# Smaller groups for the second pair's gelu, one v2 product moved up, and one copy cut in halves

### What does this kernel compute?

```python
x = x + gated_linear_attention(layernorm(x))          # D = 256, 4 heads
y = layernorm(x)
P = y @ U1                                            # 256 -> 64
H = gelu(P @ V1 + b1)                                 # 64 -> 1024, tanh form
Q = H @ U2                                            # 1024 -> 64
x = x + Q @ V2 + b2                                   # 64 -> 256
```

### What was edited?

The banks of the feed-forward part are dealt out anew. Gelu of the second pair takes its chunks in groups of 2, 2 and 4, with two banks a group, where it took 4 and 4. The product with v2 is one tile a call; tile 0's is issued between the second and the third step of the second pair's contraction, and tile 1's behind the last step. The copy of the second pair's q is made in two copies of 128 columns, and the products of tile 2 and tile 3 each wait for one of them. VectorE's `result(0)` stands ahead of these copies.

```diff
@@ -186,9 +186,20 @@
         SCORE_BANK = ((7, 5), (2, 6))
         YT_BANK = (3, 4, 7, 5)
         PROJ_BANK = (1, 0, 6, 2)
-        X2NT_BANK, P_BANK = (3, 4, 7, 5), (1, 2)
-        H_BANK = (3, 0)
-        LOW2_BANK, FF_BANK = (6, 7), (5, 2, 3, 4)
+        X2NT_BANK, P_BANK = (3, 4, 6, 5), (1, 2)
+        HIDDEN = ((4, (3, 4)), (4, (0, 1))), ((2, (3, 4)), (2, (0, 1)), (4, (5, 6)))
+        LOW2_BANK, FF_AT = (7, 2), ((7, 0), (0, 0), (3, 0), (4, 0))
+
+        def hidden_at(pair, fc):
+
+            first = 0
+            for n, ab in HIDDEN[pair]:
+                if fc < first + n:
+                    return ab, slice((fc - first) * P, (fc - first + 1) * P), first + n
+                first += n
+
+        def ff_at(j):
+            return banks[FF_AT[j][0]][:, FF_AT[j][1]:FF_AT[j][1] + D]
 
         def tile(t, m, j):
             return t[:, m, j * P:(j + 1) * P]
@@ -380,9 +391,9 @@
             def gelu(pair, fcs):
 
                 for fc in fcs:
-                    act.wait_ge(h_ps, FC * pair + (fc // 4 + 1) * 4)
-                    both = H_BANK[fc // 4]
-                    act.activation(hT[pair][:, fc, :].rearrange("p (a t) -> p a t", a=2), bank[:, both:both + 2, (fc % 4) * P:(fc % 4 + 1) * P],
+                    (a, b), c, group = hidden_at(pair, fc)
+                    act.wait_ge(h_ps, FC * pair + group)
+                    act.activation(hT[pair][:, fc, :].rearrange("p (a t) -> p a t", a=2), bank[:, a:b + 1, c],
                                    ACT.Gelu_apprx_tanh, bias=b1[:, fc:fc + 1]).then_inc(gelu_done, 1)
 
             def weight_hi(name):
@@ -634,12 +645,14 @@
 
             def second_low(pair):
                 dve.wait_ge(low2_ps, pair + 1)
-                dve.tensor_copy(qT[:, pair * PT:(pair + 1) * PT], banks[LOW2_BANK[pair]][:, 0:PT]).then_inc(qT_done, 1)
+                n = (PT, P)[pair]
+                for a in range(0, PT, n):
+                    dve.tensor_copy(qT[:, pair * PT + a:pair * PT + a + n], banks[LOW2_BANK[pair]][:, a:a + n]).then_inc(qT_done, 1)
 
             def result(j):
                 dve.wait_ge(ff_ps, j + 1)
                 dve.wait_ge(x2b_done, j + 1)
-                dve.tensor_tensor(res[:, j, :], banks[FF_BANK[j]][:, 0:D], x2b[:, j, :], ALU.add).then_inc(res_done, 1)
+                dve.tensor_tensor(res[:, j, :], ff_at(j), x2b[:, j, :], ALU.add).then_inc(res_done, 1)
 
             keys_rest()
             for m in range(MC):
@@ -666,8 +679,8 @@
             second_norm(3)
             first_low(1)
             second_low(0)
+            result(0)
             second_low(1)
-            result(0)
             result(1)
             result(2)
             result(3)
@@ -885,11 +898,12 @@
 
                 pe.wait_ge(pT_done, pair + 1)
                 for fc in fcs:
-                    if pair > 0 and fc % 4 == 0:
-                        pe.wait_ge(gelu_done, fc + 4)
+                    ab, c, _ = hidden_at(pair, fc)
+                    if pair > 0 and fc in (0, 2):
+                        pe.wait_ge(gelu_done, (4, FC)[fc // 2])
                     for i in range(2):
                         r = slice(i * RF, (i + 1) * RF)
-                        s = mm(banks[H_BANK[fc // 4] + i][:, (fc % 4) * P:(fc % 4 + 1) * P], v1[r, fc, :], pT[r, pair, :], start=True, stop=True)
+                        s = mm(banks[ab[i]][:, c], v1[r, fc, :], pT[r, pair, :], start=True, stop=True)
                     s.then_inc(h_ps, 1)
 
             def contract(pair, bs):
@@ -903,10 +917,10 @@
                     if b == 3:
                         s.then_inc(low2_ps, 1)
 
-            def finish(pair):
-                pe.wait_ge(qT_done, pair + 1)
-                for j in (2 * pair, 2 * pair + 1):
-                    mm(banks[FF_BANK[j]][:, 0:D], qT[:, j * P:(j + 1) * P], v2[:, :], start=True, stop=True).then_inc(ff_ps, 1)
+            def finish(copy, js):
+                pe.wait_ge(qT_done, copy + 1)
+                for j in js:
+                    mm(ff_at(j), qT[:, j * P:(j + 1) * P], v2[:, :], start=True, stop=True).then_inc(ff_ps, 1)
 
             def warm_up(n):
 
@@ -1005,9 +1019,12 @@
             first_rank(1)
             contract(0, (3,))
             hidden(1, range(FC))
-            contract(1, range(4))
-            finish(0)
-            finish(1)
+            contract(1, (0, 1))
+            finish(0, (0,))
+            contract(1, (2, 3))
+            finish(0, (1,))
+            finish(1, (2,))
+            finish(2, (3,))
 
 
 def chunk_rows(w):
```

### Where does the old version spend its time?

One profiled execution on the slowest core, in us unless ns is written; L12 is line 12 of the kernel. 1 busy time (PEld: TensorE's weight loads), 2 busy tenths in 40 slices (PEclk: granted clock), 3 DMA queues, 4 the chain that ended last, 5 costly groups with the idle time before them and its releaser, 6 DMA issues.

```text
span 77.5 us, 1456 instructions; the slowest of 8 cores (75.9 to 77.5 us)
## 1 busy us (share of the span) xinstructions
PE 71.1 (92%) x536; PEld 58.9 (76%) x536; DVE 45.1 (58%) x115; ACT 39.8 (51%) x98; POOL 32.2 (42%) x55
## 2 busy tenths in 40 slices
PE   4969999699999999999999999999997998998950
PEld 4937998575989878898998999889984593593520
DVE  1744849719991299897099800689978454120370
ACT  1524030597479939995700309985285049549100
POOL 5604392760019950993950003992068337000000
PEclk9999999999999999999999999999999999999998
DMA  0879999982000000000000000000000000000034
GB/s 3 223 179 210 320 277 310 319 297 85 12 0 0 0 4 0 0 0 8 8 0 0 0 0 8 0 0 0 0 0 0 0 0 0 8 0 0 0 131 140
DMA packets 3063, 4.93 MB, mean 64 GB/s; under 512 B 480, under 2 KB 1904, under 8 KB 3056
## 3 DMA queue, kind: packets, MB, share of 16 engines
q1 hardware_dynamic: 2880, 4.79, 20.9%
q10 hardware_dynamic: 176, 0.05, 0.4%
HBM read 4.31 MB, written 0.52 MB: 62 GB/s over the span
## 4 chain that ended last, share of the span: by engine, by line
PE 75%; ACT 9%; DVE 7%; issue 3%; POOL 1%; ACTq 0%; POOLq 0%
PE bank L728 11%; PE bank L914 10%; PE bank L681 5%; PE bank L816 5%; PE bank L683 5%; PE bank L682 5%; PE bank L892 4%; PE bank L774 4%; ACT hidden L385 3%; PE bank L901 3%; ACT xn_own L340 3%; PE bank L829 3%; PE bank L792 3%; PE bank L909 2%; PE bank L690 2%
## 5 line engine op out<-in xcount | busy, mean ns | idle before, releaser
L914 PE MATMUL bank<-zeros 128*128 128x128 f32 x32 | 7.8, 431 | 1.1 <-POOL zeros L250 1.1
L914 PEld LDWEIGHTS bank<-zeros 128*128 128x128 f32 x32 | 7.1, 330 | 1.7 <-POOL zeros L250 1.1
L611 DVE SCALAR_TENSOR_TENSOR gate<-bank,rrms,gate 128x128 f32<-128x128 f32 x16 | 4.5, 343 | 4.5 <-POOL rrms L313 4.4
L358 ACT ACTIVATE gate<-bank 128x512 f32<-128x512 f32 x4 | 2.4, 598 | 6.3 <-PE bank L683 6.3
L367 ACT ACTIVATE hidden<-bank 128x128 f32<-128x128 f32 x16 | 4.2, 287 | 2.3 <-PE bank L829 2.3
L269 POOL TENSOR_TENSOR wv_lo<-wv,wv_hi 128x1024 fp32r<-128x1024 f32 x1 | 2.9, 2853 | 5.8 <-ACT wv_hi L390 5.8
L385 ACT ACTIVATE soft<-bank,pack 128x256 f32<-128x256 f32 x8 | 3.2, 476 | 2.9 <-PE bank L892 2.9
L892 PEld LDWEIGHTS bank<-pT,v 64*128 64x128 f32 x64 | 3.7, 188 | 0.7 <-DVE pT L633 0.4
L859 PE MATMUL bank<-wo,wg 128*128 128x256 f32 x16 | 4.3, 389 | 0.0
L313 POOL TENSOR_TENSOR rrms<-meansq,neg_half 128x4 f32<-128x4 f32 x4 | 4.0, 1008 | 0.3
L335 ACT ACTIVATE xT_pre_hi<-bank 128x512 fp32r<-128x512 f32 x2 | 1.2, 597 | 5.7 <-PE bank L690 5.7
(11 more groups left out here) (172 smaller groups left out, 204.3 us busy)
## 6 DMA issues: line engine op xcount, KB each, us to landing
x_pre<-x_pre_dram SPq DMA_DIRECT2D x4, 128.0 KB, 4.1
x_own<-x_own_dram SPq DMA_DIRECT2D x2, 256.0 KB, 6.5
wv<-wv_dram SPq DMA_DIRECT2D x1, 512.0 KB, 8.7
wg<-wg_dram SPq DMA_DIRECT2D x1, 512.0 KB, 10.2
wo<-wo_dram SPq DMA_DIRECT2D x1, 512.0 KB, 11.0
v<-v_dram SPq DMA_DIRECT2D x1, 512.0 KB, 11.1
out<-x_pre SPq DMA_DIRECT2D x4, 128.0 KB, 2.0
wk<-wk_dram SPq DMA_DIRECT2D x1, 256.0 KB, 4.3
```

The source lines that it names most:

```text
L611: yj = dve.scalar_tensor_tensor(out=y[:, j, e], in0=banks[SCORE_BANK[pair][hh]][:, i * dv:(i + 1) * dv], scalar=rrms[:, j, 2 * m + hh:2 * ...
L914: mm(banks[WARM_BANK][:, 0:P], zeros[:, :], zeros[:, :], start=True, stop=True)
```

### How long did it take before?

| what | value |
|---|---|
| time, median of 2 runs | 79.65 us (79.47 to 79.84) |
| profiled execution: its own time | 79.26 us |
| profiled execution: span of the slowest core (core 1) | 77.5 us (cores 75.9 to 77.5) |
| TensorE busy | 71.1 us, 92% of the span |
| ScalarE busy | 39.8 us, 51% |
| VectorE busy | 45.1 us, 58% |
| TensorE's share of the chain that ended last | 75% |

### What did the forecast say?

TensorE, no longer gelu, was to bound the second pair's end: tile 1's product from 72.54 us plus three products of 1.455 us ends at 74.0 against 74.67 us; 79.65 - 0.65 = 79.0 us, range 78.5 to 79.6 us.

### Did it help?

New time over old: 0.9892, so faster.

| | before | after |
|---|---|---|
| time, median | 79.54 us (78.81 to 80.04, 10 runs) | 78.52 us (78.08 to 79.41, 11 runs) |
| ratio | | 0.9892, 95% interval 0.9846 to 0.9939 |
| span of the profiled core | 77.5 us | 76.5 us |
| spans of the eight cores | 75.9 to 77.5 us | 75.9 to 76.5 us |
| TensorE busy | 71.1 us, 92% | 69.4 us, 91% |

The kernel is faster by 1.1%, that is 0.86 us with an interval of 0.49 to 1.22 us (79.54 us times one less the ratio and its bounds).

What follows compares the result with a forecast made beforehand.

Steps and rivals of the forecast that it cites:

- Gelu starts and ends 0.57 us sooner, half of what four chunks take: Second pair's gelu: with groups of two chunks it starts after half of 1.15 us, so starts and ends 0.57 us sooner.
- TensorE, not gelu, becomes the limit: Second pair's end: TensorE makes hidden chunks until 69.85 us, only then contracts; tile 1's product starts at 72.54, not 72.73 us.
- A contraction step takes 0.54 us without waits, and the first one starts at the time of before: Second pair's contraction: four steps at 0.54 us each, counted from 69.89 us; with waits for gelu they took 2.84 us.
- Tile 0's product takes 0.485 us inside the contraction: Second pair's contraction: four steps of 0.54 us and tile 0's v2 product at 0.485 us come to 2.65 us.
- Three products in place of four, at 0.485 us each: Behind the contraction: three v2 products take 1.455 us and end at 74.0 us, against 74.67 us with four.
- The half copy hides behind tile 1's product: Second pair's q: a half copy takes about 0.29 us and is hidden by tile 1's v2 product.
- Each of the two half copies might stall TensorE by 0.3 us, and steps might pace at 0.65 us (the way to slower): Second pair's end: slower steps leave 0.23 us of gain, copy stalls end TensorE about 0.4 us later; kernel at 80.0 us.

### Why was the prediction right, and where its terms were off?

The forecast was 79.0 us, a gain of 0.65 us from 79.65 us, with a range of 78.5 to 79.6 us. The kernel takes 78.52 us against 79.54 us, at the lower edge of that range: inside it, but with more gain than forecast. In the traces the part of the kernel that was changed became 0.64 us shorter, from 6.87 to 6.23 us between the second pair's first hidden matmul and the end of the last v2 product.

**The main cause** is that gelu of the second pair starts 0.45 us sooner. With the groups of 2, 2 and 4 chunks as the only part of the change, those 6.87 us became 6.41 us, 0.46 us of the 0.64 us. Taken the other way round it is much the same: the moved product and the half copies without the new groups gave 6.65 us, and the groups on top of them the last 0.42 us. Moving tile 0's product on top of the groups gained only 0.03 us (6.38 us), as TensorE then had to wait for the copy of q. Halving the copy as well took away nearly all of this wait and brought the other 0.15 us (6.23 us). Halving the copy without moving the product brought nothing (6.42 us).

- *Gelu starts and ends 0.57 us sooner, half of what four chunks take.* This was too large by 0.12 us, though the forecast's sum doesn't use it. Gelu started 1.21 us after the first hidden matmul before, and 0.76 us after it now. The price of a group is not proportional to its chunks. In the trace of before, the first two chunks (8 records) took 0.71 us and the first four (16 records) 1.16 us; the difference is the 0.45 us that was gained. The timeline of the kernel before, cut at 68.30 us and at 68.70 us, shows both:

```profile
67.79 0.71 PE L892 MATMUL bank<-pT,v 64*128 64x128 f32 x8
...
67.79 1.16 PE L892 MATMUL bank<-pT,v 64*128 64x128 f32 x16
```

  The eight further records add 0.45 us. The other 0.26 us (0.71 - 0.45), about what one such record lasts (0.278 us on average), are the same in both.

- *TensorE, not gelu, becomes the limit.* Right. The chain after has no piece of ScalarE behind 67.56 us. A second product put into the contraction delayed its last two steps by 0.43 us, which is a full product, so there was no slack left. It holds for the whole change only: with the groups alone the last step still waited 0.53 us for gelu.
- *A contraction step takes 0.54 us without waits, and the first one starts at the time of before.* Both a little too slow: two steps take 1.02 us now (69.50 to 70.52 us) and the other two 1.01 us, 0.13 us less than 4 x 0.54 us, and the first starts 1.98 us after the first hidden matmul, where it was 2.10 us. Before, it had waited for gelu (0.24 us of idle time at its weight loads, 69.89 us), which the forecast left in. Together these gave 0.25 us more than forecast.
- *Tile 0's product takes 0.485 us inside the contraction.* Too small: it holds TensorE for 0.63 us, from 70.52 to 71.15 us. Two products in that place took 1.06 us, so a further one costs 0.43 us, and 0.20 us comes with going over to the product's full-width weights and back to the contraction's 64-column ones. No wait for gelu is in it, though the trace names gelu behind the weight loader's idle time there (0.33 us before 71.15 us): the next step needs the first six chunks, and the sixth gelu runs from 70.08 to 70.58 us. The Trainium skill, TensorEngine Tiling (Array Packing), Key Properties, has the rule that a change of the tiling mode (not merely of the tile) drains TensorE. The trace agrees with it as far as it goes: 0.20 us beyond the product itself. Record by record it is more, as the product's own start is late too:

```profile
70.20 0.39 PE L915 MATMUL bank<-hidden,u 128*64 128x256 f32 x2
...
70.84 0.38 PE L923 MATMUL bank<-v,qT 128*128 128x256 f32 x1
...
71.63 0.60 PE L915 MATMUL bank<-hidden,u 128*64 128x256 f32 x4
```

  From the last pair of records ahead of the product (70.20 us) to the first pair of the second step behind it (71.63 us) it is 1.43 us. In an unbroken row records start 0.22 us apart (70.54, 70.76 and 70.97 us with both products inside). Three such distances would be 0.65 us and the product 0.43 us, so going over and back costs 0.35 us in all. The product's second record starts 0.32 us after its first (70.52 and 70.84 us). In the kernel with the whole copy, where a product had only waited for that copy behind another of its kind, this distance was 0.32 us as well. So behind a change of the weights' width the product starts as slowly as behind a stop. No run here separates the drain from other costs of the change-over.
- *Three products in place of four, at 0.485 us each.* The mechanism was right and the size a little off: before, four took 1.99 us; now three take 1.59 us (forecast 1.455 us), 0.40 us less and not 0.485 us. The forecast had 0.19 us from products that start sooner (72.54 against 72.73 us) and 0.485 us from the product that leaves the end. By place this is close: the trace has 0.24 us (4.64 us after the first hidden matmul against 4.88 us) and 0.40 us. By cause it is not: the separate kernels give 0.46 us to the groups and 0.18 us to the moved product and the halves on top of them, or, put in the other order, 0.22 us to these and 0.42 us to the groups. The sum came out at 0.67 us where the trace shows 0.64 us by luck. The steps gave 0.25 us more than forecast, the moved product 0.145 us less and the three products 0.085 us less. And the forecast counted its gain from 72.73 us, the chain's start of the products, where the timeline, from which its 69.89 us comes, has 72.67 us: 0.06 us that were never there. The sum, unrounded, is 0.675 + 0.25 - 0.145 - 0.085 - 0.06 = 0.635 us.
- *The half copy hides behind tile 1's product.* Right but for 0.03 us, and the forecast gave it no price. Two half copies took 0.49 us together but let TensorE go on after the first. Two products in an unbroken row took 1.13 us, so three would take 1.56 us; they took 1.59 us. With one whole copy of 0.42 us they took 1.73 us.
- *Each of the two half copies might stall TensorE by 0.3 us, and steps might pace at 0.65 us (the way to slower).* Neither happened: the two copies together cost 0.03 us, and a step took 0.51 us.

**What stays open.** The timed gain is 0.86 us with an interval of 0.49 to 1.22 us, so the 0.64 us of the trace lie inside it. The remainder of 0.22 us isn't explained. The other timings show the same looseness: with both products inside the contraction the trace has 0.20 us of gain, and the interval of the timing, 0.24 to 1.04 us (79.67 us times 1 - 0.997 and 1 - 0.987), lies just above it. The eight cores of one execution reach the changed part up to 1.77 us apart (66.02 to 67.79 us before), and the slowest core's time contains that. All of this scatter comes from the kernel's first 27 us, which the change leaves alone: from the first matmul of `wv_hi` and `xT_own_hi`, which starts at 24.48 to 26.26 us before and 24.96 to 25.97 us after, to the changed part each core takes 41.53 to 41.57 us with either kernel. Behind the last v2 product the cores take 2.98 us on average before and 3.04 us after, so the remainder isn't there either in these two traces. That the scatter is the cause of the remainder was not shown.

The mean span of all cores with a granted clock of 0.99 or more is a steadier count, good to about 0.1 us here. Over the runs taken side by side it was 76.86 us for the kernel before. With the groups alone it was 76.42 us and with the moved product and the half copies alone 76.65 us, gains of 0.44 and 0.21 us that match the traces' 0.46 and 0.22 us. With both products inside it was 76.52 us, a gain of 0.34 us beside 0.20 us, and with the whole copy, over four runs, 76.16 us, 0.70 us beside 0.49 us. The changed kernel's was 75.99 us, 0.87 us beside 0.64 us, but its runs were not taken beside those 25. So where groups and moved product come together, this mean too gains 0.1 to 0.2 us more than the trace shows, and the scatter of the slowest core may not be all of it. What it is stays open.

### What carries over to other kernels?

When a hand-over in groups is made finer, read the time of the smaller group from the trace; part of a group's time does not shrink with its size (two chunks 0.71 us, four 1.16 us). Work that is moved away from the end may have been hiding the work of another engine there: here the moved product had been hiding a copy, and only halving that copy turned 0.03 us into 0.18 us. And where all cores agree within 0.01 us on a stretch but differ by over 1 us ahead of it, measure from the stretch's own first instruction, and use the total time only as a check.

### What was not expected of the hardware?

Putting a single full-width product between two contraction steps with 64-column weights held TensorE for 0.20 us beyond the 0.43 us of one more such product, and for 0.35 us beyond them with the product's own late start counted in. A copy of 256 columns out of PSUM took 0.42 us and one of 128 columns 0.28 us, yet two of 128 in a row took only 0.49 us:

```profile
72.28 0.49 DVE L650 COPY qT<-bank 128x128 f32<-128x128 f32 x2 [0.60 <-PE bank L915]
...
72.49 0.28 DVE L650 COPY qT<-bank 128x128 f32<-128x128 f32 x1
```

The second starts at 72.49 us, before the first is over. Cutting the copy cost 0.07 us of VectorE's time and released TensorE 0.14 us sooner.
